# Shifted self keys, value copies on ScalarE, router logits read in PSUM, cross key masks on GpSimd

## The chip, the core and the metric

The kernel runs on one core of a Trainium2 chip. Five engines work beside each other, each in its own order and tied only by semaphores: TensorE (PE, matrix products and transposes), VectorE (DVE), ScalarE (ACT), GpSimd (POOL) and SyncE (SP, which issues DMAs). The metric is the device time of one execution in microseconds; smaller is better.

## The reference

One decoder layer works on x, 64 sequences of 128 tokens with 128 features (all f32):

```python
x = x + self_attention(layernorm(x))        # 8 heads of 16, 2 key/value heads, window of 32 keys, a sink term
x = x + cross_attention(layernorm(x), ctx)  # 16 heads of 8; 120 context rows for each sequence
x = x + moe(layernorm(x))                   # 16 experts, top 2 by router logits, and a shared expert
```

In self attention a query sees itself and the 31 keys before it. The softmax has one more term, exp(sink - m), that belongs to no key: it only enlarges the sum. Keys, queries and values have biases, and so has the output projection. The shared expert runs on every token; each token's row also goes to its two experts, weighted by the sigmoid of its two largest logits.

## The kernel before

A tile is one sequence, 128 tokens on 128 partitions. The first phase is a software pipeline over the 64 tiles: one call of `step(i)` on each engine does nine stages for different tiles, by the table `SKEW` (L57): layer norm 1 two tiles ahead, the self projections (`sproj`) one ahead, self attention (`self`) and layer norm 2 of tile i, the cross projections (`xproj`) of tile i-1, cross attention (`cross`) of i-2, its output (`xout`) and layer norm 3 of i-3, shared expert and router (`ffn`) of i-4. The order within a step is the order in which the code of each engine is written; nothing reorders it. Steps 6 to 61 run in a hardware loop of two steps a turn, the others are unrolled. The second phase works out the table of expert blocks and runs 72 pairs of blocks through the experts; a third gathers their results.

What the change touches lies in the first phase.

- PSUM has eight banks. `SC[0]` is banks 0 and 1, `SC[1]` banks 2 and 3, and `M2`, `M3` are banks 2 and 3 again; `M0`, `M1` are banks 6 and 7. Self scores and the second half of the cross scores use `SC[0]`, the first half of the cross scores `SC[1]`. So nothing can be written to `M3` before VectorE has read the first half's scores for the last time, in `cross_less(0)` (L752, which writes `z_x` and counts `x_z`).
- Self attention: scores (L381, L384) of each block of 32 queries against 64 key places; `rowmax` and `nmax_s` on VectorE (L760, L764); ScalarE subtracts the maximum in eight instructions (L608) and GpSimd writes the sink's term into key place 0 of each block of 64 (L975); TensorE transposes (L423), ScalarE exponentiates (L621), then TensorE multiplies with the values `v_s` (L472) and sums the exponentials (L475); VectorE takes the reciprocal `rden_s` (L836) and scales (`oT_s`, L843); TensorE projects (L493); VectorE adds the residual (L862).
- The values of the next tile are projected near the end of the step (L484 into `M3`). VectorE moves them to `v_s` with bias and a mask that zeroes the sink's row, in two instructions (L856).
- Router: TensorE writes 16 logits (L409) into `M1`; VectorE copies them to SBUF (`logit`, L770), since the shared expert's matmuls (L413) overwrite that bank and wait for the copy; `top` (L791) and `top_i` (L797) read the copy.
- Cross keys: ScalarE writes `k_x`, four copies of the keys each masked to its own heads, with four instructions (L656), after `q_s` and `k_s` (L646, L648).
- Cross output: `tile X = PS + xb_x` on VectorE (L812) stands behind `cross_less(1)`; L472 waits for it (`x_done`), as both use `M0`.
- GpSimd: in each step the sink's term, the rows to be sent, the two residuals with bias `xb_x`, `xb_s` (L984, L988), then `root` (L963, L966, L969) for layer norm 1 and 3, two indirect DMAs of the sent rows (L999), and `root` for layer norm 2.

## Time and profile before

| | us |
|---|---|
| median of 3 runs (lowest, highest) | 1127.97 (1126.7, 1130.56) |
| the profiled execution | 1125.73 |
| its span, first to last instruction | 1123.7 |
| PE busy, share of the span | 960.1, 85% |
| DVE busy | 888.6, 79% |
| ACT busy | 725.1, 65% |
| POOL busy | 558.7, 50% |

Busy shares are means over three phases: the pipeline over the tiles takes up to about 870 us, the rest is the table, the experts and the gathering. The page's 40 slices show PE and DVE at 9 tenths or more from the third slice to the thirtieth, at the full granted clock. A step is read best as the time from one `rowmax` (L760) to the next. All times below are from the start of the span.

### The profile page before, as it was taken

To read this page: it belongs to the slowest core of one execution; us is meant where nothing else is said; L and a number is where in the kernel's file an instruction comes from. 1 tells how busy PE (TensorE), PEld (TensorE's weight loads), DVE (VectorE), ACT (ScalarE), POOL (GpSimd) and SP (SyncE) were. 2 spreads that over 40 slices of the span, in tenths; PEclk is the share of its full clock that TensorE was granted. 3 is DMA by queue.
4 is the path that set the end of the run, shared out by engine and by line. 5 is a ranking of instruction groups with operands and counts; after the bars stand their busy time and mean duration, and the time that the engine had idled before them with its cause. 6 is when DMAs were issued, how large, how long until landed. Compare 5 with 4: busy or idle time off the path is not lost. (4 is left out here: it accounts for less than half of the span.)

```text
span 1123.7 us, 39553 instructions
## 1 busy us (share of the span) xinstructions
PE 960.1 (85%) x11750; PEld 698.9 (62%) x11751; DVE 888.6 (79%) x2556; ACT 725.1 (65%) x2268; POOL 558.7 (50%) x1174
## 2 busy tenths in 40 slices
PE   4799999999999999999999999999996588889810
PEld 2466766676766677666767666766664366666600
DVE  2589999999999999999999999999886344444548
ACT  3677777777777777777777777777763144444400
POOL 1245555554555444555445554445543177777730
PEclk9999999999999999999999999999999599999965
DMA  5000000000000000000000000000020243333359
GB/s 175 11 18 24 18 21 21 18 21 21 18 21 21 18 23 19 18 23 18 18 23 18 21 21 18 21 21 18 16 49 18 72 109 101 103 105 103 103 163 314
DMA packets 69218, 55.20 MB, mean 49 GB/s; under 512 B 10432, under 2 KB 63424, under 8 KB 69184
## 3 DMA queue, kind: packets, MB, share of 16 engines
q1 hardware_dynamic: 50944, 31.58, 10.1%
q0 software_dynamic: 8704, 17.91, 4.8%
q10 hardware_dynamic: 9536, 5.30, 1.6%
q8 instruction: 17, 0.28, 0.1%
q14 instruction: 17, 0.14, 0.0%
HBM read 32.66 MB, written 24.20 MB: 51 GB/s over the span
## 5 line engine op out<-in xcount | busy, mean ns | idle before, releaser
L963 POOL TENSOR_SCALAR var_ln<-mv_ln 128x1 f32<-128x1 f32 x192 | 36.3, 189 | 294.5 <-DVE mv_ln L737 289.9
L1013 POOL DMA_INDIRECT made_rows<-rows_out,rows_in x144 | 137.9, 958 | 64.6 <-issue 39.1
L999 POOL DMA_INDIRECT sent_rows<-rows_sent,row_i x128 | 130.8, 1022 | 61.6 <-issue 42.5
L752 DVE TENSOR_TENSOR z_x<-PS,max_x 128x960 f32<-128x960 f32 x128 | 148.1, 1157 | 2.5 <-issue 0.3
L372 PE MATMUL PS<-pack_first,z_x 128*120 128x128 f32 x1024 | 147.7, 277 | 2.5 <-DVE z_x L752 2.5
L745 DVE TENSOR_REDUCE max_x<-PS 128x8 f32<-128x960 f32 x128 | 147.3, 1151 | 1.9 <-PE PS L360 1.9
L597 ACT ACTIVATE e_x<-PS 120x512 f32<-120x512 f32 x256 | 144.2, 622 | 6.0 <-PE PS L372 5.5
L360 PE MATMUL PS<-k_x,q_x 32*128 32x480 f32 x512 | 137.5, 613 | 2.8 <-ACT z_s L608 2.8
L372 PEld LDWEIGHTS PS<-pack_first,z_x 128*120 128x120 f32 x1024 | 114.9, 138 | 15.3 <-issue 12.5
L966 POOL TENSOR_TENSOR rstd_ln<-var_ln,minus_half 128x1 f32<-128x1 f32 x192 | 106.4, 554 | 29.8 <-POOL var_ln L963 29.2
L608 ACT ACTIVATE z_s<-PS,nmax_s 128x63 f32<-128x63 f32 x512 | 111.3, 333 | 7.2 <-DVE nmax_s L764 7.1
L914 DVE SCALAR_TENSOR_TENSOR g_e<-th_e,PS 128x256 f32<-128x256 f32 x72 | 30.3, 421 | 93.4 <-ACT th_e L680 93.4
L593 ACT ACTIVATE xn_ln<-X,shift_ln,rstd_ln 128x128 f32 (+1 forms) x192 | 89.9, 502 | 15.1 <-POOL shift_ln L969 14.9
L656 ACT ACTIVATE k_x<-PS,bxk_half,pack_first 128x120 f32<-128x120 f32 x256 | 96.3, 489 | 0.0
L648 ACT ACTIVATE k_s<-PS,bk_half,pack_first 128x128 f32<-128x128 f32 x256 | 95.8, 461 | 0.0
L538 PE MATMUL PS<-w_up,xT_e 128*128 x288 | 83.3, 413 | 10.5 <-issue 4.9
L413 PE MATMUL PS<-xT_f,pack_third 128*128 128x128 f32 x512 | 75.0, 290 | 19.5 <-DVE logit L770 19.5
L614 ACT ACTIVATE GATE<-top 128x2 f32 (+1 forms) x64 | 13.0, 204 | 114.6 <-DVE top L791 114.6
L413 PEld LDWEIGHTS PS<-xT_f,pack_third 128*128 128x128 f32 x512 | 62.8, 193 | 25.8 <-DVE logit L770 25.8
L836 DVE RECIPROCAL rden_s<-PS 128x128 f32<-128x128 f32 x64 | 61.3, 958 | 15.8 <-PE PS L475 15.8
L969 POOL TENSOR_SCALAR shift_ln<-mv_ln,rstd_ln 128x1 f32<-128x1 f32 x192 | 50.5, 263 | 41.3 <-POOL rstd_ln L966 41.3
L404 PE MATMUL PS<-e_x,v_x 120*32 120x128 f32 x2048 | 69.2, 276 | 0.0
(145 smaller groups left out, 2247.9 us busy)
## 6 DMA issues: line engine op xcount, KB each, us to landing
rows_in<-sent_rows SPq DMA_DIRECT2D x144, 64.5 KB
back<-made_rows SPq DMA_DIRECT2D x32, 256.0 KB, 5.3
X<-x SPq DMA_DIRECT2D x64, 64.0 KB, 1.8
out<-X ACTq DMA_DIRECT2D x32, 128.0 KB, 4.9
ctx_now<-ctx SPq DMA_DIRECT2D x64, 60.0 KB, 1.8
made_rows<-rows_out,rows_in POOLq DMA_INDIRECT x144, 2.3
w_up<-gate_up SPq DMA_DIRECT2D x1, 2048.0 KB, 7.9
sent_rows<-rows_sent,row_i POOLq DMA_INDIRECT x128, 2.4
```

The costliest lines, as they stand in the source:

```text
L360: mm = pe.matmul(SC[1 - half][:, b, 0:4 * SK], q_x[32 * g:32 * g + 32, :], k_x[32 * g:32 * g + 32, :, :].rearrange("p h k -> p (h k)"), st ...
L372: mm = pe.transpose(TR[c % 2][0:SK, j * P:(j + 1) * P], z_x[:, 4 * c + j, :], ident[:])
L413: mm = pe.matmul(M1[:, c * P:(c + 1) * P], w_shared[:, c * P:(c + 1) * P], xT_f[:], start=True, stop=True)
L597: nc.scalar.activation(e_x[0:SK, 4 * c:4 * c + 4, :], TR[c % 2][0:SK, :].rearrange("p (h q) -> p h q", q=P), ACT.Exp, scale=1.0 / XD ** 0. ...
L608: z = nc.scalar.activation(z_s[:, h, 1:], SC[0][:, h // 4, (h % 4) * 2 * WIN + 1:(h % 4 + 1) * 2 * WIN], ACT.Identity, bias=nmax_s[:, h:h ...
L648: k = nc.scalar.activation(k_s[:, h, WIN:], M2[:, 376:504], ACT.Identity, bias=bk_half[:, h:h + 1], scale=half_s[:, h:h + 1])
L656: k = nc.scalar.activation(k_x[:, h, :], M2[:, P:P + SK], ACT.Identity, bias=bxk_half[:, h:h + 1], scale=half_x[:, h:h + 1])
L745: nc.vector.tensor_reduce(max_x[:, 8 * half:8 * half + 8], SC[1 - half][:, :, 0:4 * SK].rearrange("p b (h k) -> p b h k", k=SK), AX.X, ALU ...
L752: nc.vector.tensor_tensor(z_x[:, part, :].rearrange("p (b h) k -> p b h k", b=2), SC[1 - half][:, :, 0:4 * SK].rearrange("p b (h k) -> p b ...
L966: nc.gpsimd.tensor_tensor(rstd[ln][:], var[ln][:], minus_half[:], ALU.pow).then_inc(S[ln + "_rstd"], 1)
L999: nc.gpsimd.indirect_dma_start(sent[:, :], bass.IndirectOffsetOnAxis(row_i[:, s:s + 1], 0), rows_sent[:, s, :], None).then_inc(S["f_sent"] ...
L1013: nc.gpsimd.indirect_dma_start(made[:, :], bass.IndirectOffsetOnAxis(rows_in[:, u, a, D:W].bitcast(U32), 0), rows_out[:, u, a, :], None).t ...
```

## The change

- The 64 key places of a block are shifted by one: place r holds what place r+1 held (`xT_s` and `k_s` are one column longer, the band mask is shifted too), so that the sink stands in the last place, `SINK` = 63, and the 63 keys before it are contiguous from a block's start.
- The values are projected in the step that uses them: L484 moves in front of the second half of the cross scores, behind the shared expert, and waits for `x_z` of the first half. ScalarE copies them to `v_s` in two instructions of 63 partitions; the sink's row of `v_s` is written once, before the first tile, with the bias negated. The value bias goes through the output projection once, into a constant `b_so` that replaces the output bias (one more transpose, copy, matmul and addition at the start).
- The logits go to `M0`, columns 256 to 271; the copy `logit` is gone, `top` and `top_i` read PSUM, and the shared expert no longer waits for it. The cross output's matmul waits for `top_i`.
- On VectorE the cross residual stands ahead of `cross_less(1)`; `rden_s` and `oT_s` ahead of `place`, `base` and `picked`. On TensorE the last transposes stand ahead of the self output projection.
- ScalarE writes the cross keys once, with bias (`kp_x`), ahead of `q_s` and `k_s`; GpSimd makes the four masked copies `k_x` in one multiplication of 128 x 480 elements, between `root` of layer norm 1 and of layer norm 3.

TensorE in one step of the loop, from the router (out of `xT_f` and `pack_second`) to the transposes of layer norm 2, before:

```order
L409 MATMUL PS<-pack_second,xT_f 128x16 [waits f_xT]
L413 MATMUL PS<-xT_f,pack_third 128x128 [waits f_logit]
L413 MATMUL PS<-xT_f,pack_third 128x128 x3
L360 MATMUL PS<-k_x,q_x 128x480 [waits s_z]
L360 MATMUL PS<-k_x,q_x 128x480
L423 MATMUL PS<-pack_first,z_s 128x128 [waits x_e,s_z0,s_z]
L423 MATMUL PS<-pack_first,z_s 128x128 x3
L249 ISA
L427 MATMUL PS<-pack_second,xcT 120x128 [waits x_z]
L232 REGISTER_ALU [waits ln2_x]
L434 MATMUL PS<-pack_first,xn_ln 128x128 [waits s_k,x_z,ctx_in]
```

and now:

```order
L413 MATMUL PS<-pack_second,xT_f 128x16 [waits s_done,f_xT]
L416 MATMUL PS<-xT_f,pack_third 128x128 x4
L250 ISA
L424 MATMUL PS<-pack_first,xT_s 64x32 [waits f_base,x_z]
L424 MATMUL PS<-pack_first,xT_s 64x32 x7
L363 MATMUL PS<-k_x,q_x 128x480 [waits s_z]
L363 MATMUL PS<-k_x,q_x 128x480
L435 MATMUL PS<-pack_first,z_s 128x128 [waits x_e,s_z0,s_z]
L435 MATMUL PS<-pack_first,z_s 128x128 x3
L440 MATMUL PS<-pack_second,xcT 120x128 [waits s_v,x_z]
L233 REGISTER_ALU [waits ln2_x]
L447 MATMUL PS<-pack_first,xn_ln 128x128 [waits s_k,x_z,ctx_in]
```

The wait for the logits' copy is gone; the value projection (`xT_s`) stands behind the shared expert and waits for `x_z`, and the cross values' projection (`xcT`) waits for `s_v`.

VectorE from the second maximum of the cross scores to the reciprocal, before:

```order
L745 TENSOR_REDUCE max_x<-PS 128x8 [waits x_sc]
L752 TENSOR_TENSOR z_x<-PS,max_x 128x960 [waits x_tr,x_max]
L812 ISA [waits x_xb,x_out_ps]
L812 TENSOR_TENSOR X<-PS,xb_x 128x128
L817 SCALAR_TENSOR_TENSOR g_f<-th_f,PS 128x256 [waits f_h,f_th]
L821 TENSOR_TENSOR h_f<-PS,g_f 128x256 [waits f_dn_ps,f_g]
L825 TENSOR_TENSOR place<-PS,base 128x16 [waits f_pick,f_rank_ps]
L731 BN_STATS stats_ln<-X 128x6 [waits ln3_mv,x_done,s_const]
L830 TENSOR_TENSOR base<-PS,base 128x16 [waits f_place]
L737 BN_AGGR mv_ln<-stats_ln 128x2 [waits ln3_x,ln3_stats,s_const]
L836 RECIPROCAL rden_s<-PS 128x128 [waits s_oT,s_pv]
```

and now:

```order
L762 TENSOR_REDUCE max_x<-PS 128x8 [waits x_sc]
L825 ISA [waits x_xb,x_out_ps]
L825 TENSOR_TENSOR X<-PS,xb_x 128x128
L769 TENSOR_TENSOR z_x<-PS,max_x 128x960 [waits x_tr,x_max]
L832 SCALAR_TENSOR_TENSOR g_f<-th_f,PS 128x256 [waits f_h,f_th]
L836 TENSOR_TENSOR h_f<-PS,g_f 128x256 [waits f_dn_ps,f_g]
L748 BN_STATS stats_ln<-X 128x6 [waits ln3_mv,x_done,s_const]
L842 RECIPROCAL rden_s<-PS 128x128 [waits s_oT,s_pv]
L754 BN_AGGR mv_ln<-stats_ln 128x2 [waits ln3_x,ln3_stats,s_const]
L848 TENSOR_TENSOR oT_s<-PS,rden_s 128x128 [waits s_out_ps,s_rden]
L852 TENSOR_TENSOR place<-PS,base 128x16 [waits f_pick,f_rank_ps]
L855 TENSOR_TENSOR base<-PS,base 128x16 [waits f_place]
```

The residual (`X<-PS,xb_x`) and the reciprocal move up; `place` and `base` move behind `oT_s`.

GpSimd from `root` of layer norm 1 to the indirect DMAs, before:

```order
L963 TENSOR_SCALAR var_ln<-mv_ln 128x1 [waits ln1_mv,ln1_rstd]
L966 TENSOR_TENSOR rstd_ln<-var_ln,minus_half 128x1 [waits ln1_var,ln1_x]
L969 TENSOR_SCALAR shift_ln<-mv_ln,rstd_ln 128x1 [waits ln1_rstd]
L232 REGISTER_ALU
L963 TENSOR_SCALAR var_ln<-mv_ln 128x1 [waits ln3_mv,ln3_rstd]
L966 TENSOR_TENSOR rstd_ln<-var_ln,minus_half 128x1 [waits ln3_var,ln3_x]
L969 TENSOR_SCALAR shift_ln<-mv_ln,rstd_ln 128x1 [waits ln3_rstd]
L999 DMA sent_rows<-rows_sent,row_i 135168x129 [waits ln3_dest,f_row,ln3_sent]
L999 DMA sent_rows<-rows_sent,row_i 135168x129
```

and now:

```order
L970 TENSOR_SCALAR var_ln<-mv_ln 128x1 [waits ln1_mv,ln1_rstd]
L973 TENSOR_TENSOR rstd_ln<-var_ln,minus_half 128x1 [waits ln1_var,ln1_x]
L976 TENSOR_SCALAR shift_ln<-mv_ln,rstd_ln 128x1 [waits ln1_rstd]
L233 REGISTER_ALU [waits x_kp]
L1001 TENSOR_TENSOR k_x<-kp_x,pack_first 128x480 [waits x_sc]
L970 TENSOR_SCALAR var_ln<-mv_ln 128x1 [waits ln3_mv,ln3_rstd]
L973 TENSOR_TENSOR rstd_ln<-var_ln,minus_half 128x1 [waits ln3_var,ln3_x]
L976 TENSOR_SCALAR shift_ln<-mv_ln,rstd_ln 128x1 [waits ln3_rstd]
L1010 DMA sent_rows<-rows_sent,row_i 135168x129 [waits ln3_dest,f_row,ln3_sent]
L1010 DMA sent_rows<-rows_sent,row_i 135168x129
```

The wait for `x_kp` and `k_x` are new; the rows around them are those of before. The line numbers under each "now" are those of the changed code.

The diff, cut to its core (four blanks stand for the sixteen of the code):

```diff
...
-                               k_s[64 * kv:64 * kv + 64, :, b:b + 2 * WIN], start=False, stop=True, tile_position=(64 * kv, b))
+                               k_s[64 * kv:64 * kv + 64, :, b + 1:b + 1 + 2 * WIN], start=False, stop=True, tile_position=(64 * kv, b))
...
-        pe.matmul(M1[:, 0:E], xT_f[:], w_router[:], start=True, stop=True).then_inc(S["f_lg_ps"], 1)
-    if runs("ffn", i):
-        wait(pe, "f_logit", n_f)
+        read(("s_done", b_s, 1), ("f_topi", b_f, 1))
+        pe.matmul(M0[:, 2 * P:2 * P + E], xT_f[:], w_router[:], start=True, stop=True).then_inc(S["f_lg_ps"], 1)
+    if runs("ffn", i):
         for c in range(4):
             mm = pe.matmul(M1[:, c * P:(c + 1) * P], w_shared[:, c * P:(c + 1) * P], xT_f[:], start=True, stop=True)
         mm.then_inc(S["f_gu_ps"], 1)
+    if runs("self", i):
+        if runs("cross", i):
+            wait_part(pe, "x_z", n_x, 2, 0)
+        read(("f_base", b_f, 1), ("x_v", b_x, 1), ("s_v", b_s, 1))
+        for b in range(P // WIN):
+            for hl in range(2):
+                mm = pe.matmul(M3[64 * hl:64 * hl + 64, b * KV * HD:(b + 1) * KV * HD], xT_s[:, b * WIN + 1:(b + 2) * WIN + 1], w_sv[:],
+                               start=True, stop=True, tile_position=(0, 64 * hl))
+        mm.then_inc(S["s_v_ps"], 1)
...
         wait_part(pe, "x_z", n_x, 2, 0)
+        wait(pe, "s_v", n_s)
         pe.matmul(M3[0:SK, 0:P], xcT[:, P:P + SK], w_xv[:], start=True, stop=True).then_inc(S["x_v_ps"], 1)
...
+        read(("s_k", n_s, 1), ("x_kp", b_xp, 1))
...
         wait(pe, "x_oT", n_xo)
+        wait(pe, "f_topi", n_f)
         pe.matmul(M0[:, 0:D], oT_x[:], w_xo[:], start=True, stop=True).then_inc(S["x_out_ps"], 1)
...
-    if runs("sproj", i):
-        read(("f_base", n_f, 1), ("x_v", n_x, 1), ("s_v", b_sp, 1))
-        for b in range(P // WIN):
-            for hl in range(2):
-                mm = pe.matmul(M3[64 * hl:64 * hl + 64, b * KV * HD:(b + 1) * KV * HD], xT_s[:, b * WIN:(b + 2) * WIN], w_sv[:],
-                               start=True, stop=True, tile_position=(0, 64 * hl))
-        mm.then_inc(S["s_v_ps"], 1)
...
+    if runs("cross", i):
+        cross_transposes(3)
     if runs("self", i):
         wait(pe, "s_oT", n_s)
         pe.matmul(M0[:, 0:D], oT_s[:], w_so[:], start=True, stop=True).then_inc(S["s_out_ps"], 1)
-    if runs("cross", i):
-        cross_transposes(3)
...
+            z = nc.scalar.activation(z_s[:, h, 0:SINK], SC[0][:, h // 4, (h % 4) * 2 * WIN:(h % 4) * 2 * WIN + SINK], ACT.Identity, bias=nmax_s[:, h:h + 1])
...
+    if runs("self", i):
+        wait(act, "s_v_ps", n_s)
+        wait(act, "s_pv", before("self", i))
+        for hl in range(2):
+            v = nc.scalar.copy(v_s[64 * hl:64 * hl + SINK, :, :, hl * HD:(hl + 1) * HD], M3[64 * hl:64 * hl + SINK, 0:P].rearrange("p (b h d) -> p b h d", h=KV, d=HD))
+        v.then_inc(S["s_v"], 1)
...
-            k = nc.scalar.activation(k_s[:, h, WIN:], M2[:, 376:504], ACT.Identity, bias=bk_half[:, h:h + 1], scale=half_s[:, h:h + 1])
...
         nc.scalar.activation(q_x[:], M2[:, 0:P], ACT.Identity, bias=bx_q).then_inc(S["x_q"], 1)
+        wait(act, "x_k", before("xproj", i))
+        nc.scalar.activation(kp_x[:], M2[:, P:P + SK], ACT.Identity, bias=bx_k).then_inc(S["x_kp"], 1)
...
+        nc.scalar.activation(q_s[:], M2[:, 248:376], ACT.Identity, bias=b_q4[:], scale=1.0 / HD ** 0.5).then_inc(S["s_q"], 1)
         for h in range(4):
-            k = nc.scalar.activation(k_x[:, h, :], M2[:, P:P + SK], ACT.Identity, bias=bxk_half[:, h:h + 1], scale=half_x[:, h:h + 1])
-        k.then_inc(S["x_k"], 1)
+            k = nc.scalar.activation(k_s[:, h, WIN:WIN + P], M2[:, 376:504], ACT.Identity, bias=bk_half[:, h:h + 1], scale=half_s[:, h:h + 1])
+        k.then_inc(S["s_k"], 1)
...
-nc.vector.tensor_scalar(b_vm[:], b_v, not_sink, None, ALU.mult).then_inc(S["s_const"], 1)
+for hl in range(2):
+    rows = slice(64 * hl, 64 * hl + 64)
+    nc.vector.tensor_scalar(v_s[rows, :, :, hl * HD:(hl + 1) * HD], b_v[rows, :].rearrange("p (a h d) -> p a h d", a=1, h=KV).to_broadcast([64, P // WIN, KV, HD]),
+                            less_sink[rows, :], None, ALU.mult).then_inc(S["s_const"], 1)
+nc.vector.tensor_copy(t_x[:, 0:P].rearrange("p (h a d) -> p h a d", h=KV, d=HD), b_v.rearrange("p (h a d) -> p h a d", h=KV, a=1).to_broadcast([P, KV, H // KV, HD])).then_inc(S["s_const"], 1)
...
+nc.vector.tensor_copy(oT_s[:], M1[:, 2 * P:3 * P]).then_inc(S["xo_b"], 1)
...
+nc.vector.tensor_tensor(b_so[:], M1[:, 3 * P:3 * P + D], b_o, ALU.add).then_inc(S["xo_b"], 1)
...
+    if runs("cross", i):
+        cross_less(0)
     if runs("ffn", i):
         wait(dve, "f_lg_ps", n_f)
-        wait(dve, "f_topi", b_f)
-        nc.vector.tensor_copy(logit[:], M1[:, 0:E]).then_inc(S["f_logit"], 1)
-    if runs("cross", i):
-        cross_less(0)
+        wait(dve, "f_gate", b_f)
+        passed(dve)
+        met(dve)
+        nc.vector.max(top[:], M0[:, 2 * P:2 * P + E]).then_inc(S["f_top"], 1)
...
     if runs("ffn", i):
+        wait(dve, "f_top", n_f)
+        passed(dve)
         met(dve)
-        wait(dve, "f_logit", n_f)
-        wait(dve, "f_gate", b_f)
-        nc.vector.max(top[:], logit[:]).then_inc(S["f_top"], 1)
+        nc.vector.max_index(top_i[:], top[:], M0[:, 2 * P:2 * P + E]).then_inc(S["f_topi"], 1)
     if runs("ln1", i):
         statistics("ln1", i, ("x_in", done("ln1", i), 16))
-    if runs("ffn", i):
-        met(dve)
-        wait(dve, "f_top", n_f)
-        nc.vector.max_index(top_i[:], top[:], logit[:]).then_inc(S["f_topi"], 1)
...
         cross_max(1)
-    if runs("cross", i):
-        cross_less(1)
     if runs("xout", i):
         wait(dve, "x_out_ps", n_xo)
         wait(dve, "x_xb", n_xo)
         nc.vector.tensor_tensor(tile(X, "xout", i), M0[:, 0:D], xb_x[:], ALU.add).then_inc(S["x_done"], 1)
+    if runs("cross", i):
+        cross_less(1)
...
+    if runs("ln3", i):
+        statistics("ln3", i, ("x_done", done("ln3", i), 1))
...
+        nc.vector.reciprocal(rden_s[:], M0[:, P:2 * P]).then_inc(S["s_rden"], 1)
+    if runs("ln3", i):
+        aggregate("ln3", i)
+    if runs("self", i):
+        wait(dve, "s_rden", n_s)
+        wait(dve, "s_out_ps", before("self", i))
+        nc.vector.tensor_tensor(oT_s[:], M0[:, 0:P], rden_s[:], ALU.mult).then_inc(S["s_oT"], 1)
...
         nc.vector.tensor_tensor(place[:], M3[:, 0:E], base[:], ALU.add).then_inc(S["f_place"], 1)
...
         nc.vector.tensor_tensor(base[:], M3[:, E:2 * E], base[:], ALU.add).then_inc(S["f_base"], 1)
-    if runs("ln3", i):
-        aggregate("ln3", i)
-    if runs("self", i):
-        wait(dve, "s_pv", n_s)
-        wait(dve, "s_oT", before("self", i))
-        nc.vector.reciprocal(rden_s[:], M0[:, P:2 * P]).then_inc(S["s_rden"], 1)
...
-    if runs("sproj", i):
-        wait(dve, "s_v_ps", done("sproj", i))
-        wait(dve, "s_pv", n_s)
-        for hl in range(2):
-            rows = slice(64 * hl, 64 * hl + 64)
-            v = nc.vector.scalar_tensor_tensor(out=v_s[rows, :, :, hl * HD:(hl + 1) * HD], in0=M3[rows, 0:P].rearrange("p (b h d) -> p b h d", h=KV, d=HD), scalar=not_sink[rows, :],
-                                               in1=b_vm[rows, :].rearrange("p (a h d) -> p a h d", a=1, h=KV).to_broadcast([64, P // WIN, KV, HD]), op0=ALU.mult, op1=ALU.add)
-        v.then_inc(S["s_v"], 1)
...
+        nc.gpsimd.tensor_tensor(xb_s[:], tile(X, "self", i), b_so[:], ALU.add).then_inc(S["s_xb"], 1)
     if runs("ln1", i):
         root("ln1", i)
+    if runs("xproj", i):
+        wait(pool, "x_kp", done("xproj", i))
+        wait(pool, "x_sc", done("cross", i), 2)
+        nc.gpsimd.tensor_tensor(k_x[:], kp_x[:].rearrange("p (a k) -> p a k", a=1).to_broadcast([P, 4, SK]), half_x.rearrange("p (h a) -> p h a", a=1).to_broadcast([P, 4, SK]), ALU.mult).then_inc(S["x_k"], 1)
...
```

## Rows read from the trace of the kernel before

**Rows 1.** Windows: us; PE, PEld, DVE, ACT, POOL busy (instructions); clock; DMA share, GB/s.

```profile
128.31:747.59 619.28, 589.80 (x8168) 430.25 (x8176) 568.48 (x1632) 480.39 (x1537) 313.74 (x769) 1.00 0.07 20
```

**Rows 2.** Timeline, VectorE, first and last full step: start, us, instruction, idle before.

```profile
64.18 0.69 DVE L760 TENSOR_REDUCE rowmax<-PS 128x8 f32<-128x512 f32 x1 [0.30 <-PE PS L384]
...
826.34 0.69 DVE L760 TENSOR_REDUCE rowmax<-PS 128x8 f32<-128x512 f32 x1
```

**Rows 3.** Timeline, VectorE, one step of the loop.

```profile
426.26 0.69 DVE L760 TENSOR_REDUCE rowmax<-PS 128x8 f32<-128x512 f32 x1 [0.43 <-issue]
...
427.13 1.15 DVE L745 TENSOR_REDUCE max_x<-PS 128x8 f32<-128x960 f32 x1
428.37 0.17 DVE L770 COPY logit<-PS 128x16 f32<-128x16 f32 x1
...
431.70 1.15 DVE L745 TENSOR_REDUCE max_x<-PS 128x8 f32<-128x960 f32 x1
432.89 1.16 DVE L752 TENSOR_TENSOR z_x<-PS,max_x 128x960 f32<-128x960 f32 x1
...
434.95 0.17 DVE L825 TENSOR_TENSOR place<-PS,base 128x16 f32<-128x16 f32 x1
...
435.50 0.96 DVE L836 RECIPROCAL rden_s<-PS 128x128 f32<-128x128 f32 x1
...
437.06 0.29 DVE L850 TENSOR_TENSOR X<-PS,X 128x128 f32 x1 [0.18 <-PE PS L490]
437.27 0.70 DVE L856 SCALAR_TENSOR_TENSOR v_s<-PS,pack_first,b_vm 64x128 f32<-64x128 f32 x2
...
438.87 0.69 DVE L760 TENSOR_REDUCE rowmax<-PS 128x8 f32<-128x512 f32 x1
```

**Rows 4.** Timeline, TensorE, the same step.

```profile
427.85 0.40 PE L409 MATMUL PS<-pack_second,xT_f 128*128 128x16 f32 x2
428.60 1.16 PE L413 MATMUL PS<-xT_f,pack_third 128*128 128x128 f32 x8 [0.35 <-DVE logit L770]
429.68 1.07 PE L360 MATMUL PS<-k_x,q_x 32*128 32x480 f32 x4
...
431.18 0.38 PE L427 MATMUL PS<-pack_second,xcT 128*120 128x128 f32 x2
...
433.83 0.25 PE L464 MATMUL PS<-hot,tri 128*128 128x16 f16 x4
434.39 0.43 PE L472 MATMUL PS<-e_s,v_s 128*32 128x32 f32 x29 [0.32 <-DVE X L812]
...
434.67 0.43 PE L475 MATMUL PS<-e_s,ones_s 128*32 128x128 f32 x7
...
435.61 0.66 PE L484 MATMUL PS<-pack_first,xT_s 128*64 128x32 f32 x16
436.20 0.49 PE L489 MATMUL PS<-pack_third,h_f 128*128 128x128 f32 x2
```

**Rows 5.** Groups by line: busy, mean ns of one, idle before, over the whole execution.

```profile
L656 ACT ACTIVATE k_x<-PS,bxk_half,pack_first 128x120 f32<-128x120 f32 x256 | 96.3, 489 | 0.0
L984 POOL TENSOR_TENSOR xb_x<-X,b_xo 128x128 f32<-128x128 f32 x64 | 28.7, 448 | 0.0
L631 ACT COPY v_x<-PS 120x128 f32<-120x128 f32 x64 | 18.2, 284 | 0.0
L975 POOL TENSOR_TENSOR z_s<-nmax_s,pack_first 128x8 f32<-128x8 f32 x64 | 13.2, 206 | 11.6 <-issue 6.5 <-DVE nmax_s L764 5.0
```

**Rows 6.** Timeline, GpSimd, from layer norm 3 to layer norm 2.

```profile
422.79 0.19 POOL L963 TENSOR_SCALAR var_ln<-mv_ln 128x1 f32<-128x1 f32 x1 [2.53 <-DVE mv_ln L737]
...
428.30 0.26 POOL L969 TENSOR_SCALAR shift_ln<-mv_ln,rstd_ln 128x1 f32<-128x1 f32 x1 [0.22 <-POOL rstd_ln L966]
```

**Rows 7.** Timeline, ScalarE, in the step of rows 3.

```profile
428.83 0.54 ACT L593 ACTIVATE xn_ln<-X,shift_ln,rstd_ln 128x128 f32 x1
...
434.03 0.37 ACT L646 ACTIVATE q_s<-PS,b_q 128x128 f32<-128x128 f32 x1 [0.32 <-PE PS L458]
```

69 lines of the change are left out of this document (32 added, 37 removed).

## The prediction, made before the run

> **What bounds the kernel now.** I read the slices first: for most of the span both PE and DVE are at 9 tenths, so the windows come next. Rows 1 cover 48 steps of the pipeline: 12.90 us a step, of which PE is busy 12.29, DVE 11.84, ACT 10.01 and POOL 6.54, at the full granted clock [rows 1]. From the first full step to the last, 59 steps take 762.16 us, 12.92 each [rows 2]. Two engines near their limit say little, so the third view is the timeline of one step, read for who waits. DVE waits 0.43 us at the loop's turn, once in two steps, where the releaser is "issue" and not another engine, and 0.18 us for the shared expert's last matmul [rows 3]. PE waits twice, both times for DVE: 0.35 us for the copy `logit` and 0.32 us for the cross residual [rows 4]. So DVE sets the pace and PE runs with about 0.7 us to spare. ACT has 2.9 us to spare in a step and POOL more than 6; they count only through the order in which they are fed.
>
> **What the change takes from DVE and PE.** DVE loses the two `v_s` instructions, 0.70 us together, and `logit`, 0.17 us [rows 3]: 0.87 us a step. With half of the 0.18 us wait, DVE alone would need 12.92 - 0.87 - 0.09 = 11.96 us. `top` and `top_i` read 16 columns in PSUM instead of SBUF; PSUM is where the copy read the same columns in 0.17 us, so I bound the difference by that, in either direction, and take none.
>
> PE keeps its instructions and loses waits. Back to back, an instruction starts about 0.08 us before the modelled end of the one before it (L413 lasts 1.16 and L360 starts 1.08 after it; L484 lasts 0.66 and L489 starts 0.59 after it) [rows 4]. So L413 can follow L409 after 0.32 us instead of 0.75, and L472 can follow L464 after its 0.25 us instead of 0.56: 0.43 and 0.31 us less. The first wait goes with the copy; the second because the residual now runs ahead of `cross_less(1)`, which is 1.16 us long. PE alone would need 12.90 - 0.74 = 12.16 us. Moving the value projection and the last transposes changes no count; what it costs is the new waits.
>
> **The loop through both engines.** The value projection now needs `M3`, so it waits for `cross_less(0)`, and the reciprocal on DVE stands so early that it waits for PE. I follow that loop from `rowmax` at 0. The first `max_x` starts at 0.87; `z_x` follows a `max_x` after 1.19 and lasts 1.16 [rows 3]; PE starts 0.06 us after its releaser's end (`logit` ends at 428.54, L413 starts at 428.60) [rows 3, 4]. The value projection starts at 3.28. From there: 0.59 for itself (L484 to L489), 4.15 from the second cross scores to the ranks (L360 to L464), 0.25 for the ranks: L472 at 8.27. L475 ends 0.71 after L472 starts, plus 0.06: the reciprocal at 9.04 [rows 4]. From the reciprocal to the next `rowmax` it is 3.37 us today; without `v_s` (0.70) and the wait of 0.18 it is 2.49. Of the four instructions from `place` up to the reciprocal, 0.55 us, three now stand behind it; part of that was cover for the latency between dependent ones, so I add all 0.55: 3.04 [rows 3]. The loop is 9.04 + 3.04 = 12.08 us, and 12.51 in a step with the loop's turn, since the 0.43 us lies on DVE between the reciprocal and `rowmax`.
>
> **What goes to ACT and POOL.** ACT gives up four `k_x` (489 ns each, overlapping) and takes one `kp_x` (0.37 us, as the one-bias `q_s`) and two copies (284 ns each, as `v_x`) [rows 5, 7]: less work than before, hidden in its 2.9 us. The copies can start when the projection ends near 4 and the cross values' projection wants them at 3.28 + 0.59 + (431.18 - 429.68) = 5.37 [rows 4].
>
> POOL gets one multiplication over 480 columns. No row shows that size. Two rows of the same operation, 206 ns at 8 columns and 448 ns at 128, give 2.02 ns a column: 0.206 + 472 x 2.02 ns = 1.16 us [rows 5]. Below, it cannot be under the 128 columns' 0.45 us; above, 480/128 of 448 ns is 1.68 us. I take 1.16. It starts when ACT has done `q_x` (0.20 after L464's start, so at 8.22) and `kp_x`: at 8.96, and ends at 10.12. The next cross scores need it only near the next `rowmax`, 1.9 us later. What is queued behind it on POOL is layer norm 3, both indirect DMAs and layer norm 2, and ACT's copies stand behind layer norm 2. That is a loop too: from layer norm 3's first instruction to layer norm 2's last 5.51 [rows 6], 0.53 to ACT's `xn` and 0.54 for it, 0.57 for the copies, 2.85 from L427 to the first query copy, 0.37 and 0.37 for `q_x` and `kp_x`, 0.12 for two handovers [rows 4, 5, 7]: 10.86 us plus `k_x`. With 1.16 it is 12.02, just under the others; with 1.68 it is 12.54.
>
> The one rule that speaks against `k_x` concerns a shared port. In rows 3 no DVE instruction names POOL as its releaser. The Trainium skill, "SBUF — State Buffer", section "Who interferes with whom", says that a VectorE instruction with two SBUF inputs and a GpSimd instruction that reads SBUF exclude each other for a whole instruction. By that rule `picked`, the only such DVE instruction after the reciprocal, would wait if `k_x` were still running near 10.4, when the reciprocal (0.96 us) and the short instructions behind it are through; with 1.16 us it is not, with 1.68 it would be, for some 0.2 us a step.
>
> **The sum.** In a step without the turn the longest loop is PE's, 12.16; in one with the turn the mixed one, 12.51. The mean is 12.34, 0.58 less than 12.92; over 59 steps 34.2 us. The partial steps at both ends gain at most the same 0.58 each, some 4 us together; I count none. The preamble gains four more DVE instructions and two PE ones of at most 128 columns ahead of the first layer norm; at 0.29 us (L850 on 128 columns [rows 3]), with what overlaps, 1.5 us. So 1125.73 - 34.2 + 1.5 = 1093.0 us against the profiled execution. The median of the runs shown is 2.24 us above that execution: 1095.3, say 1095 us. The likeliest case's own range is 1085 (12.16 in every step, the turn hidden: 0.76 us by 59 is 44.8) to 1105 (12.51 in every step).
>
> **Rivals.**
> - More is gained. PE's sum holds what it needs today, small handovers included; if these shrink with the waits, PE has slack below 12.16 us and DVE's 11.96 binds: 0.96 us by 59 is 56.6, and 1125.73 - 56.6 + 1.5 + 2.2 = 1073 us. For it: every sum above uses full latencies. Against: PE's starts already follow each other with no gap that a row shows, and DVE's turn is paid in full today.
> - Half is gained. The old waits come back under new names: the cross values wait for ACT's copies because POOL serves layer norm 2 late, at `k_x` = 1.68 us 12.54 a step, and a little more with `picked` held: 12.54 to 12.7, 1107 to 1116 us, around 1110. For it: three loops lie within 0.2 us of each other, and such loops add up. Against: `k_x` must be at its upper bound.
> - It gets slower. The multiplication's two operands are both broadcast, one of them with the same element repeated along the row; no row shows that on POOL with more than 8 columns. The POOL loop passes 12.92 when `k_x` passes 2.06 us. At 2.5 us it is 13.36 a step: 1125.73 + 59 x 0.44 + 1.5 + 2.2 = 1155 us. Against: two rows give a slope that would have to double.
> - Nothing moves. DVE's 0.87 us was real work, but if the reciprocal's and projection's new waits together eat 0.58 us a step, the time stays at 1128. For it: PE has only 0.7 us of waits to give up. Against: both of them lose their cause, and the new ones come out at 0.35 us in the loops above, only behind the turn.
>
> **How the numbers follow.** Forecast 0.56, more 0.10, half 0.19, nothing 0.06, slower 0.09. A difference under 0.3%, 3.4 us, can't be told from none here. The first three cases are all faster by more: 0.85; same 0.06, slower 0.09. The range of 1080 to 1123 us takes in the forecast, most of the case above it and the half gain; left out are "nothing", "slower" and the lower part of "more", about 0.2 together.
>
> **What would show it.** On PE: no wait before L416, the shared expert; a wait before L424 for `z_x` of up to half a microsecond, mostly behind the loop's turn; no wait for the residual before L486. On DVE: the reciprocal (L842) released by PE's L489 after some 0.1 to 0.4 us. On POOL: `k_x` (L1001) near 1.2 us, started by ACT's `kp_x`, and layer norm 3 not later than its own statistics allow. On ACT: the copies (L622) released by `xn` or L424, not by layer norm 2 late on POOL. The step from `rowmax` to `rowmax`: 12.2 and 12.5 in turn. I am wrong if `k_x` takes over 1.7 us, if PE waits for `s_v` at L440, or if the step stays above 12.7.

## The result and the profile after

The changed kernel takes 1091.84 us (median of 4 runs, 1090.45 to 1092.8) against 1128.13 us (4 runs, 1126.7 to 1130.56) in the same comparison: a ratio of 0.968, interval 0.966 to 0.970. The profiled execution took 1091.9 us, with a span of 1090.0 us at a clock of 0.961. The forecast was 1095 us.

The windows first, as [rows 1], over 48 steps of the changed kernel (us; PE, PEld, DVE, ACT, POOL busy with their instructions; granted clock; DMA share, GB/s):

```profile
121.04:707.31 586.27, 575.13 (x8162) 423.65 (x8160) 537.04 (x1489) 463.89 (x1489) 366.87 (x817) 1.00 0.07 21
```

A step is 586.27 / 48 = 12.21 us instead of 12.90. PE is busy 11.98 of it (12.29 before), DVE 11.19 (11.84), ACT 9.66 (10.01), POOL 7.64 (6.54). As in [rows 2], the first full step and the last, on the timeline of VectorE (start, us, instruction, idle before it):

```profile
70.96 0.69 DVE L777 TENSOR_REDUCE rowmax<-PS 128x8 f32<-128x512 f32 x1
...
796.02 0.69 DVE L777 TENSOR_REDUCE rowmax<-PS 128x8 f32<-128x512 f32 x1
```

The span now splits into three parts. From the start to the first full step: 64.18 us before, 70.96 after, 6.78 lost. Over the 59 steps: 762.16 before, 725.06 after, 37.10 gained. Behind the last: 1123.7 - 826.34 = 297.36 before, 1090.0 - 796.02 = 293.98 after, 3.38 gained. Together 33.7 us, which is the difference of the spans.

One step on VectorE, to be read against [rows 3]:

```profile
401.75 0.69 DVE L777 TENSOR_REDUCE rowmax<-PS 128x8 f32<-128x512 f32 x1
...
403.89 1.16 DVE L769 TENSOR_TENSOR z_x<-PS,max_x 128x960 f32<-128x960 f32 x1
...
410.39 0.28 DVE L748 BATCH_NORM_STATS2 stats_ln<-X 128x6 f32 x1
410.72 0.96 DVE L842 RECIPROCAL rden_s<-PS 128x128 f32<-128x128 f32 x1
...
411.92 0.16 DVE L852 TENSOR_TENSOR place<-PS,base 128x16 f32<-128x16 f32 x1
412.12 0.17 DVE L855 TENSOR_TENSOR base<-PS,base 128x16 f32<-128x16 f32 x1
412.21 0.18 DVE L857 TENSOR_TENSOR picked<-hot,place 128x32 f32<-128x32 f16 x1
412.52 0.18 DVE L862 TENSOR_REDUCE row_i<-picked 128x2 uint32<-128x32 f32 x1
...
413.57 0.18 DVE L754 BATCH_NORM_AGGREGATE mv_ln<-stats_ln 128x2 f32<-128x6 f32 x1
414.18 0.69 DVE L777 TENSOR_REDUCE rowmax<-PS 128x8 f32<-128x512 f32 x1 [0.43 <-PE PS L387]
```

And TensorE in the same step, against [rows 4]:

```profile
403.68 0.40 PE L413 MATMUL PS<-pack_second,xT_f 128*128 128x16 f32 x2
403.92 1.14 PE L416 MATMUL PS<-xT_f,pack_third 128*128 128x128 f32 x8
405.10 0.66 PE L424 MATMUL PS<-pack_first,xT_s 128*64 128x32 f32 x16
...
409.79 0.25 PE L478 MATMUL PS<-hot,tri 128*128 128x16 f16 x4
409.97 0.46 PE L486 MATMUL PS<-e_s,v_s 128*32 128x32 f32 x32
410.24 0.45 PE L489 MATMUL PS<-e_s,ones_s 128*32 128x128 f32 x8
...
413.09 0.67 PE L387 MATMUL PS<-k_s,q_s 64*32 64x256 f32 x16
```

Between L413 and L416 there is no wait any more, and none ahead of L486. The value projection L424 starts 0.05 us after `z_x` ends, the reciprocal L842 0.03 us after L489 ends. So the loop rowmax, `z_x`, L424, L489, reciprocal, rowmax closes with no gap above 0.05 us. VectorE alone comes close to it: its row ahead of the reciprocal, the statistics, ends at 410.67, so it stands idle there for 0.05 us only. The 0.43 us ahead of the second rowmax is the turn of the hardware loop, as before, although the row names L387: that ends at 413.76, 0.01 us after VectorE's own last row. The waits of the steady stretch 150 to 700 us (us in total, times, longest; PEld is TensorE's weight load):

```profile
ACT xn_ln L599 <- POOL shift_ln L976: 49.3, 45, 1.2
...
PEld PS L424 <- DVE z_x L769: 13.9, 45, 0.4
...
DVE rowmax L777 <- PE PS L387: 9.4, 22, 0.4
...
PE PS L424 <- DVE z_x L769: 4.4, 22, 0.2
```

`z_x` holds the projection in every step (45 loads), and holds the matmuls themselves only 0.20 us in 22 of them. Last, ScalarE and then GpSimd in this step, against [rows 6, 7]:

```profile
405.89 0.49 ACT L599 ACTIVATE xn_ln<-X,shift_ln,rstd_ln 128x128 f32 x1 [1.22 <-POOL shift_ln L976]
406.29 0.51 ACT L622 COPY v_s<-PS 63x128 f32<-63x128 f32 x2
```

```profile
410.99 0.99 POOL L1001 TENSOR_TENSOR k_x<-kp_x,pack_first 128x480 f32<-128x480 f32 x1 [2.21 <-ACT kp_x L659]
```

The copies stand right behind `xn_ln`, which waits for GpSimd's layer norm 2 in each step. `k_x` takes 0.99 us and ends at 411.98, ahead of `picked` (412.21).

### The profile page after: what moved, and what is told of

Read it like the earlier page. It is cut to its first block and busy times, and to the rows that moved or that the text cites. A ratio compares the mean times of both kernels' runs of the same rounds, so it can differ in the third digit from the quotient of the medians.

```text
span 1090.0 us, 39621 instructions
## 1 busy us (share of the span) xinstructions
PE 947.9 (87%) x11753; PEld 694.1 (64%) x11754; DVE 848.4 (78%) x2368; ACT 701.1 (64%) x2203; POOL 628.6 (58%) x1238
## 5 line engine op out<-in xcount | busy, mean ns | idle before, releaser
L1001 POOL TENSOR_TENSOR k_x<-kp_x,pack_first 128x480 f32<-128x480 f32 x64 | 63.3, 989 | 145.9 <-ACT kp_x L659 145.9
L603 ACT ACTIVATE e_x<-PS 120x512 f32<-120x512 f32 x256 | 141.4, 615 | 5.7 <-PE PS L375 5.5
L842 DVE RECIPROCAL rden_s<-PS 128x128 f32<-128x128 f32 x64 | 61.3, 957 | 19.2 <-PE PS L489 17.1
L416 PE MATMUL PS<-xT_f,pack_third 128*128 128x128 f32 x512 | 73.7, 288 | 0.0
L691 ACT ACTIVATE th_e<-PS 128x256 f32<-128x256 f32 x72 | 27.6, 383 | 60.2 <-PE PS L545 60.2
L545 PEld LDWEIGHTS PS<-w_up,xT_e 128*128 128x128 f32 x288 | 50.4, 195 | 24.4 <-issue 16.6
```

Source lines behind the costliest of these rows:

```text
L545: mm = pe.matmul(GU[(u - 1) % 2][:, a * 2 * EH:(a + 1) * 2 * EH], xT_e[:, a, :], w_up[:].rearrange("p e n -> p (e n)")[:, bass.ds(expert_a ...
L603: nc.scalar.activation(e_x[0:SK, 4 * c:4 * c + 4, :], TR[c % 2][0:SK, :].rearrange("p (h q) -> p h q", q=P), ACT.Exp, scale=1.0 / XD ** 0. ...
```

## The experiments

Theory 1: a step is the longest of a few loops that pass through several engines; after the change it is the one of VectorE and TensorE above, and other loops lie just under it. Its rivals: VectorE's own work alone sets the pace, so that whatever frees ScalarE, GpSimd or TensorE is without effect (theory 2); or each part of the change brings its own share (theory 3). Each ratio is against the kernel before on the same chip; the step is the mean over 37 to 45 steps between 150 and 700 us, from rowmax to rowmax. The medians of the kernel before lie between 1126.58 and 1128.33 us on the chips used, so a difference in us between two rows is good to about 2 us.

| run | time, us | ratio to before, interval | step, us |
|---|---|---|---|
| before | 1128.13 | 1 | 12.90 |
| after | 1091.84 | 0.968, 0.966 to 0.970 | 12.21 |
| a1_masks_back | 1116.61 | 0.992, 0.989 to 0.994 | 12.63 |
| a2_residual_back | 1092.25 | 0.970, 0.968 to 0.972 | 12.22 |
| a3_logit_back | 1110.49 | 0.985, 0.983 to 0.987 | 12.51 |
| a4_values_alone | 1147.88 | 1.018, 1.016 to 1.021 | 13.12 |
| m1_masks_alone | 1130.34 | 1.004, 1.002 to 1.005 | 12.95 |
| v1_all_but_values | 1215.66 | 1.077, 1.074 to 1.080 | 14.50 |
| v2_old_tail | 1109.69 | 0.984, 0.982 to 0.986 | 12.71 |
| b1_kx_twice | 1136.33 | 1.008, 1.007 to 1.010 | 12.95 |
| b2_scores_first | 1099.51 | 0.976, 0.974 to 0.977 | 12.41 |
| b5_copies_late | 1087.73 | 0.965, 0.963 to 0.967 | 12.19 |
| b3_four_steps | 1086.25 | 0.964, 0.963 to 0.966 | 12.10 |
| b6_late_four | 1084.38 | 0.962, 0.960 to 0.963 | 12.11 |

**a1_masks_back.** The key masks on ScalarE again, its order as before:

```diff
-  (ACT) nc.scalar.activation(kp_x[:], M2[:, P:P + SK], ACT.Identity, bias=bx_k)
-  (POOL) nc.gpsimd.tensor_tensor(k_x[:], kp_x broadcast, half_x broadcast, ALU.mult)
+  (ACT, behind q_s, k_s and q_x) for h in range(4):
+      nc.scalar.activation(k_x[:, h, :], M2[:, P:P + SK], ACT.Identity, bias=bxk_half[:, h:h + 1], scale=half_x[:, h:h + 1])
```

> The changed kernel with one part undone: ScalarE writes the cross keys of a step in four instructions with the masks in them, behind q_s and k_s, as before; GpSimd does no k_x. Theory 1 (a step is the longest of a few loops through several engines): the four k_x put 1.14 us more on ACT between the query copy and the ffn layer norm xn. The loop PE L472 -> query copy 0.63, queries to the end of xn 5.13 (434.03 to 439.16 in the trace before), 0.06, L399 to L424 2.57, L424 to L472 4.47 is 12.86 us, against 12.215 a step now: 1091.8 + 59 x 0.645 = 1130 us (1115 to 1135), and PE waits for ACT's xn before the transposes L399. Theory 2 (VectorE sets the pace and ACT's idle 2.3 us a step cover the rest): 1092 us, no change.

Measured: 1116.61 us, 24.8 more than after. Theory 2 falls. ScalarE's rows of one step, then TensorE's first transposes of that step and of the next:

```profile
410.69 1.51 ACT L669 ACTIVATE k_x<-PS,bxk_half,pack_first 128x120 f32<-128x120 f32 x4
...
412.98 0.94 ACT L600 ACTIVATE xn_ln<-X,shift_ln,rstd_ln 128x128 f32 x2
```

```profile
401.36 0.33 PE L399 MATMUL PS<-pack_first,xn_ln 128*128 128x128 f32 x1 [0.44 <-ACT xn_ln L600]
...
413.98 0.33 PE L399 MATMUL PS<-pack_first,xn_ln 128*128 128x128 f32 x1 [0.61 <-ACT xn_ln L600]
```

TensorE's L399 waits for ScalarE's `xn_ln`, which stands behind the four `k_x`. From one L399 to the next it is 12.62 us, and 12.65 to the one after, while rowmax to rowmax takes 13.08 and 12.18 in turn: a loop of ScalarE and TensorE that hardly feels the turn, 0.24 us shorter than expected, sets the step. The 2.5 us (12.21 - 9.66) that ScalarE is idle in a step of after were no room in that loop.

**m1_masks_alone.** The same part alone, put into the kernel before (the diff above, the other way round).

> The kernel before with one part of the change alone: ScalarE writes q_x and kp_x first, GpSimd multiplies the cross keys with the masks (k_x) behind layer norm 1. Theory 1 (a step is the longest of a few loops): before, VectorE's own work sets 12.92 us a step, and the ACT loop that this part shortens, 12.5 us as the run with the masks put back shows (62.7 us from rowmax to rowmax over 5 steps), lies under it; so no change, 1127 us (1122 to 1130). Theory 3 (each part of the change brings its own share, and the masks bring the 25 us that putting them back took away): 1127 - 25 = 1102 us.

Measured: 1130.34 us, 0.2 to 0.5% slower. What costs 25 us when it is taken out of the changed kernel brings nothing when it is put into the old one. Theory 3 falls.

**a2_residual_back.** `cross_less(1)` again ahead of the cross residual:

```diff
+                if runs("cross", i):
+                    cross_less(1)
                 if runs("xout", i): ... # X + xb_x
-                if runs("cross", i):
-                    cross_less(1)
```

> The changed kernel with the cross residual again behind the second subtraction cross_less(1). What the prediction took off for it was PE's whole wait of 0.31 us on the way from the value projection to the reciprocal; if that wait comes back whole, 1091.8 + 59 x 0.31 = 1110 us. Theory 1: in the trace of after the residual would end about 409.88 (max_x start 407.28 + 2.54 as before + 0.06) and PE comes to the cross values at 409.97, since its other steps have moved back as against DVE; so no wait and 1092 to 1095 us.

Measured: 1092.25 us, the time of after. The residual on VectorE and the cross values on TensorE, in one step:

```profile
409.97 0.28 DVE L827 TENSOR_TENSOR X<-PS,xb_x 128x128 f32 x1
```

```profile
410.40 0.46 PE L486 MATMUL PS<-e_s,v_s 128*32 128x32 f32 x32
```

The residual ends at 410.25 and L486 starts at 410.40 without a wait. In the new order of TensorE the old wait of 0.32 us [rows 4] would be gone without this part.

**a3_logit_back.** The copy `logit` and its place ahead of the first subtraction, and its wait at the shared expert:

```diff
+                    wait(pe, "f_logit", n_f)          # ahead of the shared expert
+                    nc.vector.tensor_copy(logit[:], M1[:, 0:E])   # ahead of cross_less(0)
-                    nc.vector.max(top[:], M0[:, 2 * P:2 * P + E]) # behind cross_less(0)
+                    nc.vector.max(top[:], logit[:])               # behind the transpose oT_x
```

> The changed kernel with the router logits copied to SBUF by VectorE again ahead of the first subtraction, and the shared expert waiting for that copy. Theory 1: the copy puts the first z_x 0.13 us later (428.37 to 428.50 in the trace before), that is on the loop DVE -> value projection -> reciprocal, and the wait of the shared expert ends under the wait for z_x: 1091.8 + 59 x 0.13 = 1099.5 us (1097 to 1103), PE's wait for z_x unchanged at about 0.2 to 0.3. Theory 2, PE's own sum sets the step: PE waits 0.43 us more, 1091.8 + 59 x 0.43 = 1117 us.

Measured: 1110.49 us, 0.30 us a step more, between the two. Waits from 150 to 700 us:

```profile
PE PS L416 <- DVE logit L786: 13.7, 44, 0.4
DVE logit L786 <- PE PS L412: 13.2, 44, 0.3
```

VectorE itself waits 0.30 us a step for the router's logits, which theory 1 as I had it left out: with the faster rest, VectorE comes to the copy before TensorE has the logits, and `z_x` behind it comes that much later. The kernel before had this wait in every second step, a kind of step that [rows 3] don't show (before, 150 to 700 us):

```profile
DVE logit L770 <- PE PS L409: 7.1, 22, 0.3
```

The copy's gain was not its 0.17 us, but that VectorE's first subtraction no longer queues behind a wait for TensorE.

**a4_values_alone.** Masks, logits, residual and VectorE's last instructions as before; only the shifted keys, the projection's new place and ScalarE's copies stay. The diffs of a1 to a3 together, and:

```diff
-  (DVE) stats_ln, rden_s, mv_ln, oT_s, place, base, picked, row_i
+  (DVE) place, stats_ln, base, mv_ln, rden_s, picked, oT_s, row_i
```

> Of the change only the shifted self keys, the value projection in its new place and the values copied by ScalarE remain; masks, logits, cross residual and the order at VectorE's end of the step are as before. Theory 1: the same ACT loop of 12.86 us binds as with the masks put back alone, so almost nothing is gained against the kernel before: 1125 to 1135 us. Theory 2, VectorE sets the pace: it has 0.17 us more than after and 0.70 less than before: 1091.8 + 59 x 0.17 = 1102 us.

Measured: 1147.88 us, slower than before by 1.6 to 2.1%, and worse than either theory had it. Waits from 150 to 700 us:

```profile
PEld PS L399 <- ACT xn_ln L599: 51.1, 42, 1.4
ACT v_s L622 <- PE PS L424: 46.2, 42, 1.1
...
DVE logit L788 <- PE PS L412: 37.3, 42, 1.1
```

Read in order, these rows say that the two loops of a1 and a3 join (no run takes the chain apart): ScalarE's `xn_ln` is late, so the transposes L399 and the router are late, VectorE waits 0.89 us a step for the logits (37.3 / 42), its `z_x` is late, the projection behind it too, and ScalarE waits 1.1 us for that. 0.70 us less work on VectorE, and a slower kernel.

**v1_all_but_values and v2_old_tail.** The projection in its old place and `v_s` on VectorE; v2 has also `place` and `base` again ahead of the reciprocal:

```diff
-  (PE, behind the shared expert) value projection       (ACT) two copies to v_s
+  (PE, ahead of h_f's projection) value projection      (DVE) two scalar_tensor_tensor to v_s
   v2 only:
+                    nc.vector.tensor_tensor(place[:], M3[:, 0:E], base[:], ALU.add)       # ahead of the reciprocal rden_s
+                    nc.vector.tensor_tensor(base[:], M3[:, E:2 * E], base[:], ALU.add)
```

> The changed kernel without its part on the values: value projection in its old place near the end of a step, v_s written by VectorE in two instructions, sink at the first key; masks by GpSimd, logits read in place, cross residual ahead and the reciprocal's new order stay. Theory 1: VectorE's own work sets the step again. It has 0.17 us less than before (the copy logit), and up to 0.09 more goes with the wait for the shared expert's last matmul: 12.92 - 0.17 to 0.26 is 12.66 to 12.75, so 1127 - 59 x 0.17 to 0.26 = 1112 to 1117 us. Theory 3 (the values' part, which alone made the kernel slower, brings nothing here either, and masks and logits brought all): 1092 us.

Measured: 1215.66 us, far from either theory. The waits (150 to 750 us) show a new one; v2 was made to take it away:

```profile
PEld PS L485 <- DVE base L837: 77.5, 41, 2.0
PE PS L485 <- DVE base L837: 67.6, 41, 1.7
```

The step of 14.50 us isn't this wait alone. Of the 37 steps, 33 take 13.68 to 14.68 us and four take 19.0 to 19.1; those four meet stretches at half the granted clock, which in the mean reads 0.93 from 300 to 700 us here and 1.00 in the other runs.

> The run without the values' part, with VectorE's place and base again ahead of the reciprocal, as before the change: in that run PE's value projection, in its old place, waited up to 2.0 us for base (77.5 us in 41 steps), since base had moved behind the reciprocal and the projection writes over the bank that base reads. What is left of the change is masks by GpSimd, logits read in place and cross residual ahead. Theory 1: that wait goes, VectorE's own work sets the step, 12.66 to 12.75 us: 1112 to 1117 us. Theory 3 (masks and logits bring the whole gain): 1092 us. If the cross residual or the masks hold another wait for the old place of the projection: 1127 us or more.

Measured: 12.71 us a step, as theory 1 has it, and 1109.69 us, 2 us below its range. So masks, logits and residual bring 1.6% (of which the residual is not tried apart). The values, together with VectorE's new order around the reciprocal, then bring 1.6% more, though without the other parts the values cost 1.8%. And the early reciprocal pays only where the projection has left its old place, for the projection writes over the bank that `base` reads.

**b1_kx_twice.** `k_x` is made twice:

```diff
+                    nc.gpsimd.tensor_tensor(k_two[:], kp_x broadcast, half_x broadcast, ALU.mult)
                     nc.gpsimd.tensor_tensor(k_x[:], kp_x broadcast, half_x broadcast, ALU.mult).then_inc(S["x_k"], 1)
```

> The changed kernel with GpSimd's multiplication for the cross keys done twice, once into a tile that nobody reads. Theory 1: GpSimd's loop (layer norm 3, two indirect DMAs, layer norm 2, ACT's copies, the queries, kp_x, k_x) is 10.86 + 2 x 0.99 = 12.84 us by the prediction's rows, 0.63 more than a step now, so 1091.8 + 59 x 0.63 = 1129 us (1115 to 1130, as one link has 0.4 us to spare: xcT ends at 408.34, L466 starts at 408.83). Theory 2: GpSimd is busy only 7.6 us a step and its 2.21 us wait for kp_x hides it: 1092 us.

Measured: 1136.33 us, 44.5 more than after, 12.95 a step. GpSimd, TensorE and VectorE in one step:

```profile
406.74 0.99 POOL L1001 TENSOR_TENSOR k_two<-kp_x,pack_first 128x480 f32<-128x480 f32 x1 [2.16 <-ACT kp_x L659]
407.69 0.99 POOL L1002 TENSOR_TENSOR k_x<-kp_x,pack_first 128x480 f32<-128x480 f32 x1
...
409.87 0.26 POOL L976 TENSOR_SCALAR shift_ln<-mv_ln,rstd_ln 128x1 f32<-128x1 f32 x1 [0.21 <-POOL rstd_ln L973]
```

```profile
397.94 0.33 PE L399 MATMUL PS<-pack_first,xn_ln 128*128 128x128 f32 x1 [0.55 <-ACT xn_ln L599]
...
410.80 0.33 PE L399 MATMUL PS<-pack_first,xn_ln 128*128 128x128 f32 x1 [0.32 <-ACT xn_ln L599]
```

```profile
407.97 0.76 DVE L857 TENSOR_TENSOR picked<-hot,place 128x32 f32<-128x32 f16 x1
```

The direction is right, the size is 6 us above the expected range, and the way it goes is not the prediction's. GpSimd's layer norm 3 stands behind both multiplications, ScalarE's `xn_ln` waits for it, L399 for that: L399 to L399 is 12.86 us here, 12.95 in the mean. It is the link that a1 broke, from the other side; no wait of TensorE in this run names the DMAs or layer norm 2. Two rows show a second cost. `picked` takes 0.76 us instead of 0.18, and ends at 408.73, 0.05 after `k_x`. The Trainium skill, "SBUF — State Buffer", section "Who interferes with whom", says that a VectorE instruction with two SBUF inputs and a GpSimd instruction that reads SBUF exclude each other for a whole instruction; this trace agrees, 0.5 us a step in the median (0.70 against 0.18).

**b2_scores_first, b5_copies_late.** The projection behind the second cross scores; in b5 ScalarE's copies also behind `GATE` and `th_f`:

```diff
+                if runs("cross", i):
+                    cross_scores(1)
                 if runs("self", i): ... # value projection
-                if runs("cross", i):
-                    cross_scores(1)
-                if runs("cross", i): ... # cross values' projection
                 if runs("sproj", i): ... # transposes
+                if runs("cross", i): ... # cross values' projection
   b5 only (ACT):
-  copies to v_s        # ahead of GATE
+  copies to v_s        # behind th_f
```

> The changed kernel with another order on PE: the second half of the cross scores ahead of the value projection, and the cross values' projection behind the three transposes, ahead of the cross output. The value projection then comes to PE about 1 us after z_x is through, so PE doesn't wait for VectorE there, and the mixed loop (rowmax, first subtraction, value projection, reciprocal, rowmax) is open. Theory 1: PE's 0.2 to 0.3 us wait goes, the reciprocal comes earlier, and VectorE's own work of about 11.87 us binds next (12.00 less the 0.13 for which it now waits for the reciprocal's sums): 1091.8 - 59 x 0.13 = 1084 us, and up to 3 less in the first steps, where PE waits for z_x at half speed; ACT's copies start about 0.45 us later, which may take some of it back: 1080 to 1090 us. Theory 2, VectorE alone sets the pace, for none of its listed waits is for PE but the turn's: 1092 us.

Measured: 1099.51 us, 7.7 more than after: neither. The waits of ScalarE and VectorE between 150 and 700 us, ScalarE's `e_s` in one step, and TensorE's first eight cross transposes there:

```profile
ACT v_s L622 <- PE PS L427: 16.7, 44, 0.4
...
DVE rden_s L842 <- PE PS L489: 7.1, 22, 0.3
```

```profile
409.00 0.53 ACT L622 COPY v_s<-PS 63x128 f32<-63x128 f32 x2 [0.31 <-PE PS L427]
...
410.07 0.59 ACT L633 ACTIVATE e_s<-PS 128x512 f32<-128x512 f32 x1
```

```profile
410.19 1.24 PE L375 MATMUL PS<-pack_first,z_x 128*120 128x128 f32 x8
```

The copies wait 0.38 us a step for the projection, `e_s` behind them ends at 410.66, and the second group of transposes, which writes over what `e_s` reads, comes that much later: 1.24 us for the eight instead of 1.04. VectorE's reciprocal then waits 0.3 us for L489 in every second step. The wait for `z_x` was exchanged for one through ScalarE.

> The order of the run with the cross scores first, with ScalarE's copies of the values moved behind GATE and th_f. In that run ACT stood 0.31 us in front of the copies, for the value projection, and so e_s ended 0.2 us too late for PE's second group of cross transposes. Behind th_f the copies would start at 5.05 us after rowmax, and the projection ends at 4.98: no wait, and e_s at 5.55 instead of 6.03. Theory 1: PE then runs without the wait for z_x that the changed kernel has (0.1 us a step in the mean of both kinds of step) and without the new one: 1091.8 - 59 x 0.1 = 1086 us (1082 to 1091). If the wait for z_x costs nothing in the changed kernel, because PE's own work of a step fills it: 1092 us.

Measured: 1087.73 us, with an interval that overlaps that of after. The step is 12.19 us against 12.21: the wait for `z_x` costs next to nothing in the steady state. Another one takes its place: of the 22 steps without a turn, 15 take 12.01 to 12.06 us, and in each of these TensorE's L502 waits 0.14 to 0.21 us for VectorE's `oT_s`; the 7 in which it waits 0.03 us or less take 11.86 or 11.87. The profiled executions differ by 2.3 us in span (1087.7 and 1090.0), and as much is there by the ninth rowmax (118.76 against 121.04 us): the gain is in the first steps (below).

**b3_four_steps, b6_late_four.** Four steps in a turn of the hardware loop; b6 with b5's order:

```diff
-LOOP_FROM, LOOP_TO = 6, TILES - 2
+LOOP_FROM, LOOP_TO = 8, TILES - 4
-            with eng.Fori(LOOP_FROM // 2, LOOP_TO // 2) as pair:
-                for half in range(2):
+            with eng.Fori(LOOP_FROM // 4, LOOP_TO // 4) as four:
+                for part in range(4):
```

> The changed kernel with four steps in a turn of the hardware loop where it has two: steps 8 to 59 in 13 turns, and four more steps written out. The 0.43 us on VectorE ahead of rowmax belongs to the loop's turn (every second step now); half of the turns go. If the turn is on the path: 26 steps of 52 have it now, 13 then, so 1091.8 - 13 x 0.43 = 1086 us. If the loop's other engines cover it: 1092 us. If more code a turn costs something itself: above 1092 us.

> The run with the late copies and the cross scores first, with four steps in a turn of the hardware loop. If both gains add: 5.5 us below that run, 1080 us (1076 to 1086), which would be below the changed kernel and the kernel before. If PE's own work sets every step in that order, the turn's 0.43 us is covered by it and the two together give no more than the better one: 1086 us.

Measured: 1086.25 and 1084.38 us. The turn is on the path, paid in full: b3 gains 5.6 us, 13 x 0.43. b6 has the steady step of b3 (12.11 against 12.10) and part of b5's gain in the first steps, so the gains add in part; it is the fastest version here, 3.8% below the kernel before, though its interval meets b3's.

## Why the prediction was right, and which steps failed

The time came out 3 us under the forecast. By terms: 59 steps were to give 34.2 us and gave 37.1. The preamble was to cost 1.5 and cost 1.6 (the first rowmax 18.26 before, 19.89 after). The first steps were to cost nothing and cost 5.1 more (6.78 in all to the first full step). The end was put at nothing and gave 3.4; no run tells why, and over all runs the stretch behind the last rowmax lies between 293.1 and 297.5 us. These terms come to 1 us, since the first steps and the rest cancel, which is luck. The other 2.2 us are the distance from profiled execution to median that the forecast added and the changed kernel doesn't have (1091.9 and 1091.84).

- **The mixed loop held.** Its links, from rowmax: projection 3.28 forecast, 3.35 measured; L486 8.27 and 8.22; reciprocal 9.04 and 8.97; to the next rowmax 3.04 and 3.03, with the turn 3.47 and 3.46. So 12.08 and 12.51 became 12.00 and 12.43, in turn. Only the sign that VectorE would wait 0.1 to 0.4 us for L489 stayed out: it is 0.05.
- **TensorE's own sum failed.** The step was "PE alone would need 12.90 - 0.74 = 12.16 us", and it was to bind without the turn. It doesn't: those steps are 12.00 long. The 12.90 is a mean over steps of 12.61 and 13.19 in turn, so half of what the turn costs stayed in a sum for the step without it; 12.61 - 0.74 = 11.87 would have left the mixed loop as the longest in both. The mean step is 12.21 instead of 12.34, 7.4 us in 59 steps; 4.5 of them went to uneven steps, which leaves the 2.9. The worst is the last but one (768.15 to 784.27, 16.12 us; 13.66 before): GpSimd's second row DMA starts 3.21 us after the first there, not 0.30 as in the step shown (403.35), so `z_s` behind it ends only at 775.23, and TensorE, whose L435 reads it, stands for 2.17 us.
- **VectorE's own sum, 11.96, was too low.** It took off 0.87 us of instructions and left out the cover that they and the new order take away. `row_i` now starts 0.31 us after `picked`, on which it depends, with nothing between them, and `base` 0.20 after `place`; before, `oT_s` and the statistics filled these gaps. Of the 0.33 us from the statistics (410.39) to the reciprocal 0.21 would pass anyway, as a2 shows (410.95 to 411.16): VectorE alone needs about 12.00 - 0.12 = 11.88 us without the turn, which is what the fastest steps of b5 take, 12.31 with it, 12.10 in the mean. So opening the mixed loop is worth 0.12 us a step at most, and b5 found 0.02. With 11.96 falls the rival "more"; the hidden turn, at the lower end of the likeliest case's range, b3 refutes.
- **The residual was right in time and wrong in its reason.** The 0.31 us does go, but not "because the residual now runs ahead": a2 puts it back and loses nothing.
- **ScalarE was costed at nothing and was a condition.** "Less work than before, hidden in its 2.9 us" was said of a part that, undone, costs 24.8 us. The idle share was read where the loop L472, queries, `xn_ln`, L399 should have been added up.
- **GpSimd's loop was added up along the wrong way.** `k_x` took 0.99 us, under the 1.16 forecast: the 2.02 ns a column from 8 to 128 columns don't hold up to 480, where it is 1.54 from 128 on. The way through the DMAs and layer norm 2 isn't the tight one; b1 shows it to be layer norm 3, `xn_ln`, L399. The sum, 10.86 + 2 x 0.99 = 12.84, met the 12.95 of b1 by chance. I had asked that ScalarE's copies not be held by a late layer norm 2: they are, by 1.1 us a step, and these rows show no price for it: `xcT` behind them (407.98 + 0.36) is still ready 0.5 us ahead of L466 (408.83).
- **The port's price was looked for in the wrong column.** The prediction found no releaser that names GpSimd; the wait shows as a longer instruction. In after `picked` misses `k_x` by 0.23 us, as it was worked out.
- **The first steps were missed.** The step from the third rowmax to the fourth, as windows, after and then before (columns as at the top), and TensorE's rows from there on, after and then before:

```profile
42.76:57.67 14.91, 12.09 (x119) 7.65 (x121) 7.95 (x13) 8.38 (x27) 3.40 (x8) 1.00 0.04 10
```

```profile
40.23:52.51 12.28, 10.14 (x119) 7.42 (x119) 8.49 (x17) 8.44 (x27) 2.61 (x9) 0.86 0.04 12
```

```profile
42.58 1.97 PE L363 MATMUL PS<-k_x,q_x 32*128 32x480 f32 x4
47.00 1.07 PE L424 MATMUL PS<-pack_first,xT_s 128*64 128x32 f32 x16 [2.45 <-DVE z_x L769]
48.00 1.97 PE L363 MATMUL PS<-k_x,q_x 32*128 32x480 f32 x4
...
57.49 1.07 PE L363 MATMUL PS<-k_x,q_x 32*128 32x480 f32 x4
```

```profile
40.00 1.07 PE L360 MATMUL PS<-k_x,q_x 32*128 32x480 f32 x4
```

14.91 us instead of 12.28, for two reasons. With no ffn yet, nothing stands between the first cross scores and the projection, so TensorE waits 2.45 us for `z_x`; in b5 the scores fill part of it. And TensorE runs at its lower clock level for longer: the same four matmuls take 1.97 us up to 50 us and 1.07 later, and 1.07 at 40.00 in the kernel before. The clock record in the trace starts only at 52.0 us (37.4 before), so that the 1.00 of this window says nothing of the rows ahead. They last as long as rows in a stretch that the record has at half: L435 takes 1.11 us at 49.90 and at 62.90, and 0.66 in a full step. The 0.86 before is a stretch of 3.4 us at half.

The next step shows the two apart. It has a wait of 1.44 us for `z_x` in after, a2 and b3. In a2 and b3 it takes 11.75 and 11.74 us, hardly more than the 11.67 before; in after, where the granted clock is 0.50 from 62.30 to 65.70 us, 13.29. With the scores first (b2, b5, b6) it takes 11.25 to 11.27, with the projection in its old place (v1, v2) 10.91 and 10.95. So the wait costs 0.5 to 0.8 us here, and about 1 us in the step before it (14.78 in b6 against 15.68 to 15.97 in a1, a2, a3, b1 and b3, whose clock records start within 0.7 us of each other). By this estimate the order accounts for under 2 of the 5.1 us, and the rest goes with the clock. The second step, which has no such wait, shows it alone: it takes 11.23 and 11.22 us in before and m1, whose records start at 37.4 and 38.7 us, and 12.12 to 12.14 in all other runs, whose records start at 48.8 us or later. Why TensorE rises later there is not shown; with v1 and v2 among them, the projection's place can't be the whole reason.

What stays open: why only some steps of b5 have the wait for `oT_s`, what holds TensorE at the lower clock level in the first steps, and what the residual brings in v2.

## What to carry to other kernels

In a software pipeline that is nearly full, add up loops, not shares: an engine idle for a fifth of the time can still be on the loop that sets the step, and a part that frees it is worth nothing or 25 us, depending on what else is in place. So a change of several parts is not the sum of its parts, and masks and values, tested one by one, would both have been thrown out here. After moving an instruction, ask who now reads or writes over its buffer late, and look at the first steps, where the work that covered its wait isn't there yet and TensorE's rows can be at another clock level than in the steady part.

## What the runs showed of the hardware

- GpSimd multiplies two broadcast SBUF operands of 480 columns in 0.99 us. The rows of 8, 128 and 480 columns (0.206, 0.448, 0.989 us) don't lie on one line: 2.02 ns a column up to 128, 1.54 from there on. They differ in their operands too, so the price of broadcasting alone isn't shown.
- `picked` on VectorE, when it met `k_x` on GpSimd, showed no idle time but a longer duration: 0.18 us became 0.76.
- A turn of the hardware loop costs VectorE 0.43 us; 13 turns for 28 made the kernel 5.6 us faster.
- The same four cross score matmuls take 1.97 us at the lower clock level and 1.07 at the higher. A window's granted clock reads 1.00 also where the trace has no clock record yet (here up to 52.0 us), so the durations have to be looked at there.
